# A blur and a binary convolution: from full-array matmuls in split float32 to sixteen 32x32 tiles

## The diff under test

The kernel is written anew around the 32x32 quarters of the array. Partitions of the x as it is loaded are 32 (two channels, 16 blocks of four rows) in each of four groups. VectorE transposes 32x32 blocks, which brings the 4x8 pixels of a block onto partitions; a blur batch is then four channels by eight images: six block offsets by sixteen matmuls of 32x32 in plain float32, with no split into parts. GpSimd copies the edge columns. ScalarE takes the signs from PSUM, GpSimd changes the signs at the edges where the norm asks for it, and VectorE transposes the signs into the layout of the convolution; nothing of them goes through DRAM. A convolution batch is nine taps by sixteen matmuls of 32x32 in bf16 and twelve more for one row. There are eight blur batches and four convolution batches, in the order of WORK. The filter still goes through DRAM, as four shifted copies that are loaded as a table and expanded by VectorE. The core of the diff, without the loading of weights and the stores:

```diff
+    Q = G = 4
+    T = 32
+    R, U = 4, 8
+    NB, NJ = H // R, W // U
+    XJ = NJ + 1
+    PAD = K1 // 2
+    P, D = 2, 2
+    SETS = B // (G * P)
+    IM = G * P
+    CH = C // (2 * Q)
+    E = 2
+    KS = CH * E
+    N = NJ * P * NB
+    LB = NB // D
+    ROUNDS = LB // G
...
+    DRS = (0, -1, 1)
+    MATS = K2 * K2 + 2 * K2
+    WARM_UP = 34
...
+    WORK = [("blur", 0, h, e) for h in range(CH) for e in range(E)]
+    WORK += [("blur", 1, 0, e) for e in range(E)] + [("conv", 0, 0)]
+    WORK += [("blur", 1, 1, e) for e in range(E)] + [("conv", 0, 1)]
+    WORK += [("conv", 1, t) for t in range(ROUNDS)]
+    DVE_BANKS = {("conv", 0, 0): 2, ("conv", 0, 1): 0, ("conv", 1, 0): 2, ("conv", 1, 1): 2}
...
+        table = sb("table", [128, KS, SHIFTS], f32)
+        taps1 = sb("taps1", [128, KS, 2, 3 * R, U], f32)
+        taps2 = sb("taps2", [128, MATS, CO * D], bf16)
+        x_rows = [sb(f"x_rows{i}", [128, IM, R * W], f32) for i in range(SETS * CH)]
+        x_edge = [sb(f"x_edge{i}", [128, IM * R, 2 * U], f32) for i in range(SETS * CH)]
+        x_t = [sb(f"x_t{i}", [128, E, XJ, IM, NB], f32) for i in range(SETS * CH)]
+        signs = [sb(f"signs{s}", [128, C, NJ, NB, P], bf16) for s in range(SETS)]
+        signs_t = [sb(f"signs_t{s}", [128, H // D, W, P], bf16) for s in range(SETS)]
+        y_sb = sb("y_sb", [128, SETS, ROUNDS, G, P, R * W], f32)
+        ps = [ctx.enter_context(nc.psum_tensor(f"ps{i}", [128, Q, 512], f32)) for i in range(2)]
...
+        def load_x(eng, s, h, part):
+            i, m = s * CH + h, IM // X_PARTS
+            eng.dma_start(
+                x_rows[i][:, part * m:(part + 1) * m],
+                bass.AP(x.tensor, ((s * IM + part * m) * C + h * E * Q) * H * W,
+                        [[R * W, 128], [C * H * W, m], [1, R * W]])).then_inc(x_loaded[i], 16)
+        def shift_filter(eng, r):
+            eng.dma_start(bass.AP(shifted, r * COPY, [[R * COPY, C], [1, COPY]]),
+                          filt_pad[:, r * PITCH:r * PITCH + COPY]).then_inc(filt_shifted, 16)
+        def load_table(eng, k):
+            eng.dma_start(table[:, k],
+                          bass.AP(shifted, k * Q * R * COPY, [[COPY, Q * R], [1, U], [1, SHIFTS]])
+                          ).then_inc(table_loaded[k], 16)
...
+        def _(sp):
+            load_filter(sp, 0)
+            load_x(sp, 0, 0, 0)
+            sp.wait_ge(filt_placed, 1)
+            for r in range(R // 2):
+                shift_filter(sp, r)
+            sp.wait_ge(filt_shifted, 16 * R)
+            for k in range(KS):
+                load_table(sp, k)
+            for i in range(1, SETS * CH):
+                load_x(sp, i // CH, i % CH, 0)
...
+            def copy_edges(i):
+                pool.wait_ge(x_loaded[i], 16 * X_PARTS)
+                pool.wait_ge(edges_zeroed, i + 1)
+                nc.gpsimd.tensor_copy(
+                    x_edge[i][:, :, PAD:PAD + U].rearrange("q a (e c) -> q a e c", e=2),
+                    bass.AP(x_rows[i], 0, [[IM * R * W, 128], [W, IM * R], [W - PAD, 2], [1, PAD]])
+                ).then_inc(edge_copied, 1)
+            def flip_edges(n):
+                _, s, h, e = WORK[n]
+                pool.wait_ge(signs_ready, P * blurs(n))
+                c0, size = h * E * Q + e, NJ * NB * P
+                for row, edge in ((0, 0), (2, NB - 1)):
+                    rows = bass.AP(signs[s], c0 * size + edge * P,
+                                   [[C * size, 128], [E * size, Q], [NB * P, NJ], [1, P]])
+                    nc.gpsimd.tensor_tensor(
+                        rows, rows, bass.AP(edge_flips, row * NJ, [[3 * NJ, 128], [0, Q], [1, NJ], [0, P]]),
+                        ALU.mult).then_inc(signs_flipped, 1)
+                cols = bass.AP(signs[s], c0 * size + P,
+                               [[C * size, 128], [E * size, Q], [(NJ - 1) * NB * P, 2], [1, (NB - 2) * P]])
+                nc.gpsimd.tensor_tensor(
+                    cols, cols,
+                    bass.AP(edge_flips, NJ, [[3 * NJ, 128], [0, Q], [NJ - 1, 2], [0, (NB - 2) * P]]),
+                    ALU.mult).then_inc(signs_flipped, 1)
...
+            def expand_taps(k):
+                dve.wait_ge(table_loaded[k], 16)
+                nc.vector.tensor_copy(
+                    taps1[:, k],
+                    bass.AP(table, k * SHIFTS + (3 * R - 1) * PITCH + U - 1,
+                            [[KS * SHIFTS, 128], [U, 2], [-PITCH, 3 * R], [-1, U]])).then_inc(taps1_ready, 1)
+            def turn_x(i):
+                line = E * XJ * IM * NB
+                dve.wait_ge(x_loaded[i], 16 * X_PARTS)
+                nc.vector.transpose(
+                    bass.AP(x_t[i], IM * NB, [[line, 128], [NB, (XJ - 2) * IM], [XJ * IM * NB, E], [1, NB]]),
+                    bass.AP(x_rows[i], PAD, [[IM * R * W, 128], [U, XJ - 2], [W, IM * R], [1, U]])
+                ).then_inc(x_turned, 1)
+                dve.wait_ge(edge_copied, i + 1)
+                for side, j in enumerate((0, XJ - 1)):
+                    nc.vector.transpose(
+                        bass.AP(x_t[i], j * IM * NB, [[line, 128], [NB, IM], [XJ * IM * NB, E], [1, NB]]),
+                        bass.AP(x_edge[i], side * U, [[IM * R * 2 * U, 128], [2 * U, IM * R], [1, U]])
+                    ).then_inc(x_turned, 1)
+            def turn_signs(s, b):
+                nc.vector.transpose(
+                    bass.AP(signs_t[s], b * R * W * P,
+                            [[H // D * W * P, 128], [U * P, NJ], [W * P, R], [1, U * P]]).bitcast(f32),
+                    bass.AP(signs[s], b * P,
+                            [[C * N, 128], [NB * P, NJ], [N, C], [LB * P, D], [1, P]]).bitcast(f32)
+                ).then_inc(signs_turned, 1)
...
+                if work[0] == "blur":
+                    _, s, h, e = work
+                    act_e.wait_ge(blur_done, blurs(n))
+                    for p in range(P):
+                        nc.scalar.activation(
+                            signs[s][:, h * E * Q + e:(h + 1) * E * Q:E, :, :, p],
+                            ps[n % 2][:, :, 0:N].rearrange("q c (j p b) -> q c j p b", j=NJ, p=P)[:, :, :, p],
+                            ACT.Sign, scale=flips[:, 1, NJ // 2:NJ // 2 + 1]).then_inc(signs_ready, 1)
+                else:
+                    _, s, t = work
+                    k = G - DVE_BANKS[work]
+                    if convs(n) == 1:
+                        act_e.wait_ge(scale_ready, 1)
+                    act_e.wait_ge(y_done, convs(n))
                     nc.scalar.activation(
+                        y_sb[:, s, t, 0:k],
+                        ps[n % 2][:, 0:k].rearrange("q g (n p) -> q g p n", p=P),
+                        ACT.Copy, scale=scale[:, 0:1]).then_inc(act_scaled, 1)
         @block.tensor
         def _(pe):
+            def taps(k, q, dr, dc):
+                return taps1[q * T:(q + 1) * T, k, dc, (1 - dr) * R:(2 - dr) * R].rearrange("q r u -> q (r u)")
+            def wait_banks(n):
+                if n == 1:
+                    pe.wait_ge(inv_ready, 1)
+                elif n > 1 and WORK[n - 2][0] == "blur":
+                    pe.wait_ge(signs_ready, P * blurs(n - 2))
+                elif n > 1:
+                    pe.wait_ge(act_scaled, convs(n - 2))
+                    if DVE_BANKS[WORK[n - 2]]:
+                        pe.wait_ge(dve_scaled, shared(n - 2))
+            pe.wait_ge(idle_zeroed, 1)
+            for _ in range(WARM_UP):
+                nc.tensor.matmul(ps[1][:, Q - 1], idle[:, 0:128], idle[:, :], start=True, stop=True)
+            pe.wait_ge(ones_turned, 1)
+            pe.wait_ge(taps1_ready, 1)
+            for g in range(G):
+                for dr in DRS:
+                    first, n = max(0, -dr), 3 - abs(dr)
+                    for dc in range(2):
+                        last = nc.tensor.matmul(
+                            ps[1][g * T:(g + 1) * T, 0, first * NJ:(first + n) * NJ],
+                            taps(0, 0, dr, dc),
+                            bass.AP(ones_t, dc * T, [[XJ * T, T], [1, n], [T, NJ]]),
+                            start=(dr == 0 and dc == 0), stop=(dr == 1 and dc == 1))
+            last.then_inc(norm_done, 1)
+            def blur(n):
+                _, s, h, e = WORK[n]
+                i, k = s * CH + h, h * E + e
+                pe.wait_ge(taps1_ready, k + 1)
+                pe.wait_ge(x_turned, 3 * (i + 1))
+                wait_banks(n)
+                for dr in DRS:
+                    low, high = max(0, -dr), NB - max(0, dr)
+                    for dc in range(2):
+                        for g in range(G):
+                            for q in range(Q):
+                                last = nc.tensor.matmul(
+                                    ps[n % 2][g * T:(g + 1) * T, q, 0:N].rearrange(
+                                        "q (j p b) -> q j p b", j=NJ, p=P)[:, :, :, low:high],
+                                    taps(k, q, dr, dc),
```

(177 more changed lines are left out.)

367 lines of the change are left out of this document (80 added, 287 removed).

## The computation

```python
y = lax.conv_general_dilated(x, filt, (1, 1), [(4, 4), (4, 4)], feature_group_count=16)
w = lax.conv_general_dilated(ones, filt[:1], (1, 1), [(4, 4), (4, 4)])
a = sign(y / w)
bw = mean(abs(wt), axis=(1, 2, 3), keepdims=True) * sign(wt)   # wt: (16, 16, 3, 3)
out = lax.conv_general_dilated(a, bw, (1, 1), [(1, 1), (1, 1)])
```

## Baseline

| what | value |
|---|---|
| time, median of 3 runs | 123.32 us (122.39 to 123.96) |
| span of the profiled execution | 120.1 us |
| TensorE matmul busy | 83.2 us (69%), 464 matmuls |
| TensorE weight load busy | 64.4 us (54%) |
| VectorE busy | 82.5 us (69%) |
| ScalarE busy | 58.4 us (49%) |
| GpSimd busy | 24.0 us (20%) |
| moved by DMA | 19.40 MB in 32,616 packets, mean 162 GB/s |
| chain that ended last | VectorE 32%, DMA 25%, ScalarE 15%, issue 11%, TensorE 7% |

### Profiler output for the unedited kernel

The page is one execution under the profiler, slowest core; times in us unless marked ns, Lnnn a source line. Parts: engine busy times, 40 slices in busy tenths (PEclk is TensorE's granted clock), DMA queues, the critical chain, the costliest instruction groups (busy, mean ns, idle before and its releaser), DMA issues.

```text
span 120.1 us, 1606 instructions
## 1 busy us (share of the span) xinstructions
PE 83.2 (69%) x464; PEld 64.4 (54%) x464; DVE 82.5 (69%) x115; ACT 58.4 (49%) x78; POOL 24.0 (20%) x46
## 2 busy tenths in 40 slices
PE   6955999997999999999549991003986768640000
PEld 2414898866878688889549991002763534420000
DVE  2245779999999999999995821000799999993000
ACT  4022444376565547555642013300799999995000
POOL 8300000109400000079202022000131145321000
PEclk9998699999999999999999999655699999998555
DMA  0878999999699998999999657655264078988783
GB/s 9 184 190 215 222 255 209 196 260 235 140 234 207 201 240 215 226 223 168 173 89 132 114 124 173 144 149 107 36 127 101 5 119 159 150 159 171 142 178 82
DMA packets 32616, 19.40 MB, mean 162 GB/s; under 512 B 18849, under 2 KB 30530, under 8 KB 32610
## 3 DMA queue, kind: packets, MB, share of 16 engines
q1 hardware_dynamic: 26514, 14.64, 59.0%
q0 software_dynamic: 1680, 2.59, 14.6%
q10 hardware_dynamic: 4416, 2.10, 8.6%
HBM read 12.83 MB, written 6.48 MB: 161 GB/s over the span
## 4 chain that ended last, share of the span: by engine, by line
DVE 32%; DMA 25%; ACT 15%; issue 11%; PE 7%; ACTq 1%; SPq 0%; DVEq 0%
DMA act_signs<-signs 16%; DVE x_pair L313 14%; ACT y_sb L491 12%; DVE band_lo L329 9%; PE ps_a L593 7%; DVE blur L349 6%; DMA taps<-act_signs 3%; DMA band<-filt_pad 3%; DMA filt_pad<-filt_rows 2%; DVE x_lo L324 2%; DMA filt_sb<-in_L_conv_filt_dram 1%; ACT x_hi L435 1%; ACTq L66 1%; ACT band_hi L439 1%; ACT signs L445 1%
## 5 line engine op out<-in xcount | busy, mean ns | idle before, releaser
L415 DVE TENSOR_SCALAR y_sb<-ps_a,scale 48x512 f32 (+1 forms) x22 | 24.0, 1112 | 12.2 <-PE ps_a L593 11.5
L593 PE MATMUL ps_a<-taps,sign_band 128*128 128x256 bf16 (+1 forms) x132 | 18.7, 288 | 15.1 <-DMA taps<-act_signs 10.4
L491 ACT ACTIVATE y_sb<-ps_a,scale 48x512 f32 (+1 forms) x22 | 24.5, 1141 | 8.1 <-PE ps_a L593 7.6
L313 DVE COPY x_pair<-x_raw 64x512 f32<-64x512 f32 x32 | 22.0, 688 | 2.8 <-DMA x_raw<-in_x_dram 2.3
L593 PEld LDWEIGHTS ps_a<-taps,sign_band 128*128 128x128 bf16 x132 | 12.2, 103 | 21.5 <-issue 15.4
L435 ACT ACTIVATE x_hi<-x_pair 128x512 fp32r<-128x512 f32 x16 | 10.1, 632 | 22.0 <-DVE x_pair L313 22.0
L550 PE MATMUL ps_a<-x_hi,band_hi 128*128 128x480 f32 (+2 forms) x60 | 16.4, 405 | 4.2 <-ACT band_hi L439 2.9
L550 PE MATMUL ps_a<-x_lo,band_hi 128*128 128x480 f32 (+2 forms) x60 | 16.3, 404 | 0.0
L550 PE MATMUL ps_a<-x_hi,band_lo 128*128 128x480 f32 (+2 forms) x60 | 15.5, 387 | 0.0
L550 PEld LDWEIGHTS ps_a<-x_hi,band_hi 128*128 128x128 f32 x60 | 11.1, 193 | 7.7 <-issue 5.8
L329 DVE TENSOR_TENSOR band_lo<-band,band_hi 128x640 fp32r<-128x640 f32 x16 | 13.1, 821 | 2.5 <-ACT band_hi L439 2.5
(11 more groups left out here) (41 smaller groups left out, 52.6 us busy)
## 6 DMA issues: line engine op xcount, KB each, us to landing
band<-filt_pad SPq DMA_DIRECT2D x10, 340.0 KB, 5.2
x_raw<-in_x_dram SPq DMA_DIRECT2D x5, 512.0 KB, 6.6
band<-filt_pad SPq DMA_DIRECT2D x12, 170.0 KB, 4.9
out_dram<-y_sb SPq DMA_DIRECT2D x15, 128.0 KB, 3.5
taps<-act_signs SPq DMA_DIRECT2D x20, 88.0 KB
x_raw<-in_x_dram SPq DMA_DIRECT2D x6, 256.0 KB, 5.8
act_signs<-signs ACTq DMA_DIRECT2D x12, 128.0 KB
taps<-act_signs POOLq DMA_DIRECT2D x12, 88.0 KB, 9.1
```

The lines of the kernel that those rows point to most:

```text
L313: last = nc.vector.tensor_copy(x_pair[p * H:(p + 1) * H, k % R].rearrange("h g j i -> h g i j"), x_raw[u * H:(u + 1) * H, pair_slot(k), :, ...
L415: nc.vector.tensor_scalar(y_sb[odd * HALF:odd * HALF + USED, bass.ds(n2, 1), g * GB:(g + 1) * GB, 1].rearrange("q a i (j e) -> q e j (a i) ...
L491: nc.scalar.activation(y_sb[odd * HALF:odd * HALF + USED, bass.ds(n2, 1), g * GB:(g + 1) * GB, 0].rearrange("q a i (j e) -> q e j (a i)", ...
L593: last = nc.tensor.matmul(bank[:, o], sign_band[:, dx].rearrange("q r m -> q (r m)"), taps[:, g, bass.ds(n, 1), place, r].rearrange("q a n ...
```

## Forecast, written ahead of the run

The prediction took TensorE, paced by weight loads one after another, as the bound: 13 us head, 37 blur, 23 convolution, 5 last eviction and stores and 3 outside the span sum to 81 us, range 66 to 106.

## Measured

Faster: a run takes 23.1% less time than it did.

The changed kernel takes 95.28 us (median of 4 runs, 93.73 to 96.62) where the kernel before, measured beside it, takes 123.41 us (122.39 to 123.96). That is 28 us less. The ratio of the two, taken over the executions within 1.5% of the quickest of their kernel, is 0.769, 95% interval 0.760 to 0.778. The time lies inside the predicted range, 14 us above the predicted 81 us.

A forecast was written before the change was run, and what follows sets the result against it.

The forecast's parts named there:

- sixteen tiles overlap: TensorE, blur and convolution: if sixteen 32x32 tiles overlap, streams cost little and weight loads set the pace; total 81 us.
- slower case: Blur: only four of sixteen tiles overlap, float32 streams at twice 432 ns; blur 83 us, total 150; slower by over 2%: 0.12.
- the bounce of the signs: Between blur and convolution: the signs' way through DRAM held the chain for 13.3 and 5.5 us; the change removes it.
- the splitting: Before the change, TensorE and VectorE passed split halves back and forth from 16 to 84 us; the change removes this.
- 13 of head: Before the first product: the filter still goes through DRAM, so a head of about 13 us stays.
- 37 of blur: TensorE in the blur: 768 small plain float32 matmuls at an estimated 48 ns per weight load, 37 us.
- 23 of convolution: TensorE in the convolution: 624 bf16 matmuls at 26 ns make 16 us; 23 allowed, as streams of 512 columns also cost.
- 5 of end: After the TensorE work: last eviction and stores, 5 us.
- 3 outside: Time outside the profiled span, 3 us.
- The weight loads as the pace: TensorE: weight loads, one after another, set the pace; 48 ns each in the blur, 26 ns in the convolution.
- a quarter of 193: Blur weight loads: 128 columns take 193 ns in split float32, so 32 columns were estimated at a quarter, 48 ns.
- the transposes that the prediction took to be hidden: VectorE's transposes of x, some 3 us a batch, should hide.

## Afterwards

### Why the prediction came out above its likeliest case

**What made the kernel faster.** Different 32x32 tiles of TensorE work at the same time. One blur record lasts 411 ns, but the next starts 21 ns later. When the same matmuls were only ordered so that one tile's six follow each other, a record came every 277 ns, and the kernel took 472.3 us instead of 95.3. That sixteen tiles overlap the prediction had right, and its slower case (four tiles at a time, 150 us) did not come. The Trainium skill, TensorE: Matmul & The Clock Gate, "Part 3: Packing small matmuls — row/col tiling", gives 10.6 times for sixteen tiles at once. Here it is 277 against 21 ns, with the clock at its lower level in the slow order, so the trace agrees in kind.

**Where the 28 us lie.** By the traces the convolution stage fell from 26.0 to 10.75 us: output on all 128 partitions takes seven evictions of 1.1 to 2.0 us instead of 44 of 1.1 us, and two of the four convolution batches run earlier, beside the blur and the signs. The blur fell from 61.5 to 50.3 us, with no splitting left on VectorE (82.5 to 25.5 us busy); the way from blur to convolution fell from 11.0 to 6.1 us; the head grew by 6.0. This split is read from the two traces; only the overlap of the tiles and the detour through DRAM were tried alone. The prediction named the bounce of the signs beside the splitting, as it held the chain for 13.3 and 5.5 us before. A store and a load of the signs through DRAM, put back alone, cost 1 to 2 us in the quickest execution (95.9 against 93.7 and 95.0 us) and 5 us by the medians (100.5 against 95.3 us). So these two transfers are a small part of the 28 us; in the kernel before most of the 13.3 us lay under blur matmuls, which ran until 72.6 us.

**The step that failed: TensorE was taken to be fed without a pause.** The sum was 13 of head, 37 of blur, 23 of convolution, 5 of end and 3 outside. Measured are 16.5 of head, 48.1 of TensorE at work and 19.0 of TensorE idle between 16.5 and 83.65 us, 9.6 of end, and 1.8 outside: 95.0 us, the profiled execution. No term stood for the 19 us of idle time. Of it 2.9 us are a wait for the last signs, and about 16 are waits for instructions: a gap follows each 128 pairs of load and matmul (the first gap after 395 pairs), with starts some 3.5 us apart. With three quarters of the columns left out in most of the blur the kernel still took 94.86 us. With the blur's instructions in a loop (fewer taps, as many matmuls) it took 78.92 us and the gaps in the blur were gone; with the same loop written out it took 94.95 us again. Why a load of instructions comes only every 3.5 us stays open. The Trainium skill, Runtime: NRT & Kernel Launch, "Instruction fetch mechanics", tells of blocks of 256 instructions and calls the cost of crossing from one to the next mostly hidden. The trace agrees with the size of the blocks (17 packets of 16 KB, bursts of 128 pairs); the cost was not hidden here, and the measurement decides.

**The weight loads as the pace.** The prediction took 48 ns for the loads of one blur matmul, one load after another, 37 us in all. Measured are two records of 21 ns, 42 ns, where the granted clock was 1.00, and 36.0 us of blur busy time, as parts of the blur ran at a lower clock (0.75 from 16.5 to 26.3 us). That the number fits is luck, as the mechanism is another: a load record lasts 109 ns, not a quarter of 193, and they start 21 ns apart, so loads overlap too. Nor do the loads alone set the 21 ns. At a granted clock of 1.00 a burst of 127 records took 1.95 us with over half of its columns left out and 2.87 us with all of them, with the same number of loads. What else sets the pace within a burst stays open.

**The convolution, and luck in the sum.** The convolution was sized too high: 13.5 us busy instead of 23. This surplus of 9.5 us covers half of the 19 us of idle time that had no term, so it is luck in part that the result lies only 14 us above the sum.

**Head and end.** The head of 13 us fits the filter's way through DRAM, whose table landed at 13.5 us (in the kernel before the first product started at 10.5 us). It left out that the transposes of x stand behind the expanded taps in VectorE's order: they begin at 13.7 and end at 16.3 us, so the first of the transposes that the prediction took to be hidden was not. The end of 5 us took the last stores as shorter than they were: 9.55 us from the last convolution matmul, of which the evictions take 1.3.

### What to carry to other kernels

Small tiles multiply the number of instructions, and that number has a price of its own: count the records (a plain float32 matmul is two), divide by 128, and look in the trace for equal bursts with gaps between them in which the engine waits for nothing that the profile shows ("issue"). Where the bursts are equal and the period holds though the work in a burst changes, shorten the instruction stream (a loop gave 16 us here) before shortening the work. Order matmuls so that neighbours use different tiles, and see whether large stores run while a long stream of instructions is being brought.

### What was not expected of the hardware

- A load of 16 KB of instructions came about every 3.5 us (17 loads in all), slower than TensorE used them up: a burst of 128 pairs, 256 instructions, took 2.0 us in bf16 and 2.7 us in float32.
- With output stores under way TensorE stood idle for 3.2 and 3.5 us at two such places; with the stores put off until the last eviction the gaps were 0.8 us and none, and the matmuls ended 6.3 us earlier (one run).
- While TensorE waits for data the instructions still arrive: with the signs sent through DRAM, after a wait of 6.65 us for them, 312 matmuls ran in 6.45 us without a gap. So a wait ahead of a long written-out stretch can cost less than its length.
- A loop on TensorE with a body of 32 matmuls showed no gap between its passes: 1152 records in 25.64 us.
